# Two of the eight output products moved ahead of the transposes of the convolved channels

**Profiler page.** How to read it: one execution, slowest core, us unless ns; L and a number is a source line. 1 busy time by engine, 2 the same in 40 slices (tenths; PEclk the granted TensorE clock), 3 DMA queues, 4 the chain that set the end, 5 groups by cost and what they waited for, 6 DMA issues and landing times.

```text
span 2078.9 us, 38343 instructions
## 1 busy us (share of the span) xinstructions
PE 1912.2 (92%) x14628; PEld 1297.3 (62%) x14628; DVE 1646.4 (79%) x2787; ACT 1101.5 (53%) x2392; POOL 584.4 (28%) x502
## 2 busy tenths in 40 slices
PE   6888878889999999999999999999999997699998
PEld 4778777776666676666666666766666664233332
DVE  3465655669889988888888998888888888688885
ACT  3333443346666666655566666565566665433332
POOL 0122221223233233333322323333232222233322
PEclk9999988999999999999999999999999999899999
DMA  7011111147677767777767777767776777876773
GB/s 289 21 42 51 34 32 32 51 119 207 182 193 203 193 189 195 194 196 195 190 183 193 203 192 191 194 189 197 197 188 183 182 203 199 203 178 174 183 185 90
DMA packets 120006, 338.64 MB, mean 163 GB/s; under 512 B 26368, under 2 KB 27392, under 8 KB 118928
## 3 DMA queue, kind: packets, MB, share of 16 engines
q1 hardware_dynamic: 119824, 336.19, 60.1%
HBM read 301.80 MB, written 34.34 MB: 162 GB/s over the span
## 4 chain that ended last, share of the span: by engine, by line
PE 60%; DVE 17%; ACT 9%; issue 9%; DMA 3%; POOL 1%; SPq 0%; DVEq 0%; ACTq 0%; POOLq 0%
PE pi L932 19%; PE pa L932 10%; PE pa L1104 9%; DVE ring L722 7%; PE pa L939 5%; PE py L1036 5%; DVE xc L803 4%; ACT prob L556 3%; PE ps L925 2%; ACT xc L575 2%; DMA x_o<-x_d 2%; PE pi L1092 2%; PE ps L980 2%; PE ps L957 2%; DVE prob_t L779 2%
## 5 line engine op out<-in xcount | busy, mean ns | idle before, releaser
L722 DVE CUSTOM_DVE_ANT_0 ring<-ring,xb,top 128x1024 f32<-128x1024 f32 x448 | 631.7, 1410 | 23.6 <-ACT xb L524 12.2
L524 ACT ACTIVATE xb<-xb,bq 128x1024 f32<-128x1024 f32 x448 | 509.5, 1145 | 140.8 <-DMA xb<-xn_d 139.3
L427 POOL TENSOR_TENSOR prob<-prob,rinv 128x512 f32<-128x512 f32 x128 | 134.1, 1051 | 580.3 <-DVE rinv L765 580.3
L932 PE MATMUL pi<-xn_t,w 128*128 128x128 f32 x2048 | 260.4, 289 | 28.8 <-DVE xn_t L750 25.3
L1036 PE MATMUL py<-ring,c_bd 128*32 128x512 f32 x2048 | 253.8, 614 | 31.0 <-DVE ring L722 31.0
L932 PEld LDWEIGHTS pi<-xn_t,w 128*128 128x128 f32 x2048 | 255.2, 205 | 43.1 <-DVE xn_t L750 28.7
L803 DVE SCALAR_TENSOR_TENSOR xc<-xr,cvec,xc 128x128 f32<-128x128 f32 x768 | 257.7, 402 | 0.6 <-ACT xc L575 0.5
L1104 PE MATMUL pa<-w_out,z_t 128*128 128x512 f32 x512 | 239.4, 609 | 0.7 <-ACT z_t L528 0.7
L556 ACT ACTIVATE prob<-ps,nmax 128x128 f32<-128x128 f32 x512 | 177.7, 356 | 2.3 <-DVE nmax L759 2.3
L1104 PEld LDWEIGHTS pa<-w_out,z_t 128*128 128x128 f32 x512 | 92.2, 191 | 114.7 <-issue 113.6
L1036 PEld LDWEIGHTS py<-ring,c_bd 128*32 128x32 f32 x2048 | 54.5, 111 | 166.4 <-issue 126.0
(11 more groups left out here) (146 smaller groups left out, 2931.3 us busy)
## 6 DMA issues: line engine op xcount, KB each, us to landing
xb<-xn_d SPq DMA_DIRECT2D x448, 512.0 KB, 5.0
xn_d<-xn_tok SPq DMA_DIRECT2D x128, 128.0 KB
zb<-xn_d SPq DMA_DIRECT2D x32, 512.0 KB, 5.4
x_tok<-in_x SPq DMA_DIRECT2D x32, 256.0 KB, 2.8
s_res<-in_cond SPq DMA_DIRECT2D x32, 256.0 KB, 3.6
s_res<-in_x_t SPq DMA_DIRECT2D x32, 256.0 KB, 6.9
x_d<-thg SPq DMA_DIRECT2D x128, 64.0 KB
x_o<-x_d SPq DMA_DIRECT2D x32, 256.0 KB, 4.6
```

The costliest lines, as they stand in the source:

```text
L427: nc.gpsimd.tensor_tensor(prob[:, j], prob[:, j], rinv[:, 4 * j:4 * j + 4, None].to_broadcast([P, 4, T]), ALU.mult).then_inc(s_pr, 1)
L524: nc.scalar.activation(xb[buf][:], xb[buf][:], ACT.Copy, scale=bq[e % 2][:, s:s + 1]).then_inc(s_u, 1)
L722: nc.vector._custom_dve(bass.dve_ops.TENSOR_ADD_SAT, out=ring[:, entry(j, s), :], in0=ring[:, entry(j, s - 1), :], in1=u, s0=top[par][:, s ...
L932: last = nc.tensor.matmul(bank[BANK[name]][:, P * m:P * m + P], weights[:, k, col + P * m:col + P * m + P], src[:, k, :], start=(k == 0), ...
```

**Starting point.**

| | before |
|---|---|
| median of 3 runs | 2080.84 us |
| the profiled execution: its time, its span | 2080.71 us, 2078.9 us |
| TensorE (PE) busy | 1912.2 us, 92% of the span |
| VectorE (DVE) busy | 1646.4 us, 79% |
| ScalarE (ACT) busy | 1101.5 us, 53% |
| GpSimd (POOL) busy | 584.4 us, 28% |
| granted TensorE clock, mean | 0.977 of full speed |
| chain that ended last, by engine | PE 60%, DVE 17%, ACT 9%, issue 9%, DMA 3% |

**Task.**

```python
def _L0_cond_ref(x, q_weight, k_weight, v_weight, w_weight, u_weight, styles, num_heads):
    x = x * s1[:, None, :]                       # then normalised over the features
    ...
    attn = jax.nn.softmax(attn, axis=-1)
    out = jnp.einsum('bhqk,bhkd->bhqd', attn, v).transpose(0, 2, 1, 3).reshape(B, S, H)
    ...
    return out + skip

def _L1_cond_ref(x, t_emb, W_in, W_conv, b_conv, ln_g, ln_b, W_xproj, W_dt, b_dt, A_log, D, W_out):
    xr, gate = jnp.split(x @ W_in.T, 2, axis=-1)
    xr = xr + t_emb[:, None, :]
    xc = silu(causal depthwise convolution of xr, 4 taps)   # 1024 channels
    xn = layer norm of xc
    Bm, Cm, dt = jnp.split(xn @ W_xproj.T, 3, axis=-1)
    ...
    h = jnp.clip(h * ad[:, :, None] + bd[:, :, None] * xt[:, None, :], -10.0, 10.0)  # per token
    yt = jnp.einsum('bd,bdh->bh', ct, h)
    ...
    y = ys.transpose(1, 0, 2) + D * xn
    return y * jax.nn.silu(gate) @ W_out.T
```

**Modification.**

`out_part(o, 0)`, the first two of the eight products, is called in slot 12, after the quad and ahead of `c0` and `c1`. Slot 13 keeps `out_part` 1 and slot 14 keeps 2 and 3. The products, their order among themselves, their bank and the waits in `out_part` stay as they are. The iterations from 35 on are not touched.

```diff
-                if s in (13, 14):
-                    for part in (2 * s - 26, 2 * s - 25):
-                        out_part(o, part)
+                for part in {13: (1,), 14: (2, 3)}.get(s, ()):
+                    out_part(o, part)
...
                     if active(i, L_SCAN):
                         gates(s, i - L_SCAN)
+                    if s == 12 and active(i, L_OUT):
+
+                        out_part(i - L_OUT, 0)
                     if active(i, L_ATT):
                         attention(s, i - L_ATT)
```

**Effect.** The edit saved 1.1% of the run time.

The kernel after the change takes 2061.22 us (median of 4 runs, 2059.59 to 2066.87); the kernel before takes 2082.47 us beside it (median of 4 runs, 2079.61 to 2089.51). The ratio is 0.9892 with a 95% interval of 0.9873 to 0.991: 21 us less, between 19 and 26 us by the interval. The profiled execution took 2059.59 us with a span of 2057.8 us, at a granted clock of 0.974 (0.977 before).

What follows compares the result with a forecast made beforehand. The prediction took TensorE to bound the steady part; filling its wait before pv saves 21 x 1.24 = 26 us, less about 1 us for new small waits, giving 2056 us, range 2050 to 2072 us.

Steps and rivals of the forecast that it cites:

- TensorE bounds the steady part: From 700 to 1700 us TensorE bounds the kernel; its wait before pv totals 21.0 us, about 1.24 us an iteration.
- the short wait before a group of the scan's readout (a quad): TensorE's wait before a readout quad, 6.7 us from 700 to 1700 us, was expected to stay.
- moving 1.82 us of products ahead: On TensorE, half of out_part 0 and 1 goes ahead of the c transposes, taking 1.23 us off its path.
- its two terms: On TensorE's path: 1.82 us less work behind pv, minus pv's start 0.59 us later.
- the later copies of the c transposes' results on ScalarE: ScalarE's c copies slide about 1.8 us into nearly five idle microseconds; no new wait expected.
- The way to a slower kernel: Late c copies delay ScalarE's scan rows and VectorE; 21 x 0.6 us more gives 2093 us; slower by over 0.2%: 0.05.
- The sum: Over iterations 12 to 32, with attention and output active together, 21 x 1.24 = 26 us, less about 1 us.
- The allowance of 1 us: About 1 us taken off the 26 us gain for new small waits.

Runs made afterwards that it cites:

- second pair: The kernel before and the changed kernel, both unchanged, each profiled once more: 2079.05 us and 2062.34 us, one run each.

**Why the prediction was right in its mechanism and a little high in its gain.**

The main cause of the gain: TensorE stood 1.23 us in every iteration before the product of probabilities and values (pv), until VectorE had copied the last transposed probabilities, and two output products whose inputs had long been ready now run in that time. In 19 steady iterations TensorE's busy time is the same before and after (1065.6 and 1065.2 us), the wait before pv fell from 23.5 us to nothing, and the stretch is 23.57 us shorter, 1.24 us each. With the two products put behind the transposes of the convolved channels (the c transposes), but still ahead of pv, the stretch took 1073.50 us against 1073.14. With nothing ahead of pv and only the small projection, a product of TensorE further on, put two output products earlier, it took 1096.62 us, and the kernel 2084.78 us against 2083.99 before. So it is the filled wait, and not the later c transposes or the earlier projection.

- That TensorE bounds the steady part, with the wait before pv as its main hole: right. After the change TensorE is busy for 1065.2 of 1073.1 us there, and the rest is the short wait before a group of the scan's readout (a quad), about 0.4 us an iteration, which stayed as foreseen. With one product ahead, 0.33 us of wait stayed and an iteration became 0.82 us shorter; with two the gain was 1.24 us; with four 1.34 us.
- That moving 1.82 us of products ahead gains only the 1.23 us of the wait, with pv 0.59 us later: the gain right, its two terms a little high. In the iterations shown, pv started 4.19 us after the quad before the change and 4.64 us after it, 0.45 us later, and the products right behind it took 1.91 us instead of 3.63, 1.72 us less. 1.72 - 0.45 = 1.27 us: still the whole wait, as both terms came out lower together.
- That the later copies of the c transposes' results on ScalarE make no new wait on the path: right. ScalarE waits 1.9 us for the transposes, and its next wait, for the small projection, fell from 4.3 us an iteration (73.7 / 17) to 2.3 us (41.4 / 18). The slide was paid from idle time.
- The way to a slower kernel, in which the later c copies hold back ScalarE's scaled rows for the scan and with them VectorE: it didn't come. In the 19 steady iterations after the change VectorE has no recorded wait for such a row. Even with four products ahead, where VectorE stood 2.2 us for pv in each iteration, an iteration took 56.39 us.
- The sum, 21 iterations times 1.24 us, less 1 us for new small waits, 25 us: the step that was off in size. The wait itself lost 25.9 us over the whole trace (28.8 to 2.9 us), but the median fell by 21 us. The allowance of 1 us left out that the start and the end of the program don't repeat. In the first pair of traces the start (up to the 19 steady iterations) was 4.6 us shorter, the steady part 23.6, the next stretch 0.4 us longer and the untouched end 6.7 us longer: 21.1 us less together. In the second pair the steady part was 22.8 us shorter and the whole only 16.7 us. For the kernel before alone, the start took 603.9 us in one trace and 598.9 in the other, and the end 277.5 and 280.0 us; it took 284.9 us in the kernel that kept the wait and only had the small projection earlier. How much of the missing 4 us is chance, and how much the change costs in the end, the runs don't separate. The measured interval, 19 to 26 us, holds the forecast 25 us, but near its edge.

**What to carry to other kernels.**

When an engine that sets the pace has one wait that returns in every iteration, work of its own that is ready by then can be put ahead of the wait; the gain is close to the smaller of the work moved and the wait (1.23 us here): 0.82 us for 0.9 moved, 1.24 us for 1.8 and no more than 1.34 us for 3.6. Look first whether the moved work's inputs and its bank are free there, and who waits for what is pushed back. Judge such a change by the steady stretch between two equal marks, which repeated here to within 1 us, while the ends moved by several.

**What the runs showed of the hardware that was not expected.**

VectorE's centring step of the inner norm (`L819`, two inputs in the on-chip memory SBUF) took twice as long, though it does the same work: 1.71 us before and 3.44 us after the change, in all 19 steady iterations. In the timeline (start, us, engine, line, operation) of the kernel before it starts 1.73 us into GpSimd's product of `zb` and `rows`:

```profile
1019.50 2.36 POOL L472 TENSOR_TENSOR zb<-zb,rows 128x1024 f32<-128x1024 f32 x1
...
1021.23 1.71 DVE L819 SCALAR_TENSOR_TENSOR xn_tok<-xn_tok,mv,rows 128x1024 f32<-128x1024 f32 x1
...
1024.86 0.27 DVE L823 SCALAR_TENSOR_TENSOR proj<-ps,rstd,w_x 128x48 f32<-128x48 f32 x1 [1.93 <-PE ps L1018]
```

After the change the two start together:

```profile
1063.12 3.45 DVE L819 SCALAR_TENSOR_TENSOR xn_tok<-xn_tok,mv,rows 128x1024 f32<-128x1024 f32 x1
1063.12 2.37 POOL L472 TENSOR_TENSOR zb<-zb,rows 128x1024 f32<-128x1024 f32 x1
...
1066.76 0.27 DVE L823 SCALAR_TENSOR_TENSOR proj<-ps,rstd,w_x 128x48 f32<-128x48 f32 x1 [0.19 <-PE ps L1018]
```

And with four output products ahead of pv VectorE is through before GpSimd starts:

```profile
1008.14 1.27 DVE L819 SCALAR_TENSOR_TENSOR xn_tok<-xn_tok,mv,rows 128x1024 f32<-128x1024 f32 x1
1010.28 2.36 POOL L472 TENSOR_TENSOR zb<-zb,rows 128x1024 f32<-128x1024 f32 x1
```

In the first two, VectorE ends about 1.08 us after GpSimd does (1022.94 against 1021.86, 1066.57 against 1065.49): of the 1.27 us that the step takes alone, 1.08 us come only when GpSimd is through, and GpSimd's 2.36 us don't change. With one product ahead the step started 0.88 us into GpSimd's product, took 2.57 us and ended 1.08 us after it too. The Trainium skill, "SBUF — State Buffer", section "Who interferes with whom", says that a VectorE instruction with two SBUF inputs contends with a GpSimd instruction that reads SBUF; these numbers agree. The extra 1.73 us an iteration make 32.9 us in the steady part, as much as VectorE's busy time rose there (from 966.8 to 998.7 us). They cost nothing here, because VectorE had stood 1.93 us behind this step waiting for the projection, and now stands 0.19 us: TensorE's last product for it (`L1018`) starts 3.2 us after the step in both kernels, so the wait became shorter only by what the step became longer. That margin is almost used up.
